# Making a weight tile's low part on GpSimd in one instruction of 1024 elements instead of two of 512

### What does this kernel compute?

```python
def _L0_ffn_ref(x, w_router, w_fc, w_proj):        # two experts, 512 -> 2048 -> 512, top-1
    ...
    h = jnp.einsum('nd,ehd->enh', x_flat, w_fc)
    a = jnp.square(jnp.where(h >= 0, h, 0.5 * h))
    expert_out = jnp.einsum('enh,edh->end', a, w_proj)
    ...
def _L1_xattn_ref(hidden_states, encoder_hidden_states, Wq, Wk, Wv, Wo, gq, gk):   # 16 heads of 128
    ...
    q = (hidden_states @ Wq).reshape(B, Sq, H, D)
    ...
    q = rmsnorm(q, gq)
    k = rmsnorm(k, gk)
    scores = jnp.einsum('bqhd,bkhd->bhqk', q, k) * scale
    attn = jax.nn.softmax(scores, axis=-1)
    out = jnp.einsum('bhqk,bkhd->bqhd', attn, v)
    ...
def _L1_ffn_ref(hidden_states, topk_idx, topk_weight, gate_weight, up_weight, down_weight):   # 16 experts, top-4
    ...
    gate = jax.lax.ragged_dot(xs, jnp.swapaxes(gate_weight, 1, 2), group_sizes)
    up = jax.lax.ragged_dot(xs, jnp.swapaxes(up_weight, 1, 2), group_sizes)
    h_act = jax.nn.silu(gate) * up
    down = jax.lax.ragged_dot(h_act, jnp.swapaxes(down_weight, 1, 2), group_sizes)
    ...
x = x + jnp.tanh(g_xattn[0]) * _L0_xattn_ref(ctx_1024, _layernorm(x, axis=-1), ...)   # state-space scan
x = x + jnp.tanh(g_ffn[0]) * _L0_ffn_ref(_layernorm(x, axis=-1), ...)
x = x + jnp.tanh(g_xattn[1]) * _L1_xattn_ref(_layernorm(x, axis=-1), ctx_1024, ...)
x = x + jnp.tanh(g_ffn[1]) * _L1_ffn_ref(_layernorm(x, axis=-1), ...)
```

### What does the change do?

GpSimd's loops for the front tiles of feed-forward, of the attention's first tiles and of the expert part call `front_low` (one instruction over 1024 elements) in place of two calls of `front_half` (512 each, of which the second one signals). These are 17 tiles made during feed-forward (15 of its own and the first two query tiles of the attention), two query tiles after it, and 42 expert tiles: 61. The tiles made during the scan keep their halves, and those of the later attention groups are made by `front_low` already.

```diff
--- before.py
+++ after.py
@@ -1544,12 +1544,10 @@
                     if n in (first, second):
                         front_half(i, n == second)
             for i in range(FC_AT + 1, Q_AT + 2):
-                front_half(i, 0)
-                front_half(i, 1)
+                front_low(i)
             pool.wait_ge(s_xn, 2 * TOK)
             for i in range(Q_AT + 2, Q_AT + 4):
-                front_half(i, 0)
-                front_half(i, 1)
+                front_low(i)
 
             def key_low(h):
                 pool.wait_ge(s_kh, h + 1)
```

### What did one profiled run look like?

One profiled execution on the slowest core, in us unless ns is written; L12 is line 12 of the kernel. 1 busy time (PEld: TensorE's weight loads), 2 busy tenths in 40 slices (PEclk: granted clock), 3 DMA queues, 4 the chain that ended last, 5 costly groups with the idle time before them and its releaser, 6 DMA issues.

```text
span 575.2 us, 8782 instructions; the slowest of 8 cores (567.8 to 575.2 us)
## 1 busy us (share of the span) xinstructions
PE 542.3 (94%) x3006; PEld 431.5 (75%) x3006; DVE 419.0 (73%) x661; ACT 344.9 (60%) x660; POOL 370.6 (64%) x259
## 2 busy tenths in 40 slices
PE   7899989987899999988999998989999999999997
PEld 4366544443588999866778887878999999999996
DVE  1779999898479789967878788855655655555564
ACT  3988667675457566555758686645555455455551
POOL 2599999896046465653786777617766767767661
PEclk9979989998999999999899999999999999999999
DMA  7484355631366789451242413115765665666540
GB/s 179 142 150 85 93 101 110 139 70 45 68 193 199 245 253 285 146 195 64 74 142 79 147 38 109 38 74 155 209 185 168 199 184 175 191 189 189 172 147 36
DMA packets 26300, 81.46 MB, mean 142 GB/s; under 512 B 3105, under 2 KB 5297, under 8 KB 26130
## 3 DMA queue, kind: packets, MB, share of 16 engines
q1 hardware_dynamic: 25664, 80.21, 48.7%
q10 hardware_dynamic: 594, 0.71, 0.5%
HBM read 79.74 MB, written 1.16 MB: 141 GB/s over the span
## 4 chain that ended last, share of the span: by engine, by line
PE 43%; DVE 7%; issue 3%; ACT 2%; POOL 0%; DVEq 0%; ACTq 0%
PE bank L278 42%; DVE p_lo L1411 1%; DVE arena L1378 1%; PE bank L717 1%; DVE nb L1367 1%; DVE k_parts L1338 1%; ACT f_hi L838 0%; DVE bn L1122 0%; PE bank L695 0%; POOL f_lo L1485 0%; DVE rr L1374 0%; DVE arena L1353 0%; DVE ssq_q L1344 0%; ACT p_hi L1070 0%; ACT xn_hi L866 0%
## 5 line engine op out<-in xcount | busy, mean ns | idle before, releaser
L1485 POOL TENSOR_TENSOR f_lo<-f_raw,f_hi 128x512 fp32r<-128x512 f32 x124 | 186.3, 1522 | 123.6 <-ACT f_hi L838 123.6
L278 PE MATMUL bank<-xn_hi,f_hi 128*128 128x256 f32 x472 | 133.2, 283 | 1.8 <-POOL f_lo L1485 1.1
L278 PE MATMUL bank<-xn_hi,f_lo 128*128 128x256 f32 x472 | 133.3, 283 | 0.0
L278 PE MATMUL bank<-xn_lo,f_hi 128*128 128x256 f32 x472 | 132.5, 283 | 0.0
L278 PE MATMUL bank<-b_hi,k_parts 128*128 128x512 f32 x304 | 107.3, 394 | 3.1 <-DVE k_parts L1285 2.5
L1118 DVE TENSOR_TENSOR b_lo<-arena,b_hi 128x512 fp32r<-128x512 f32 x76 | 83.2, 1095 | 36.8 <-ACT b_hi L844 36.6
L278 PEld LDWEIGHTS bank<-xn_hi,f_hi 128*128 128x128 f32 x472 | 90.2, 191 | 6.2 <-POOL f_lo L1485 1.3
L278 PEld LDWEIGHTS bank<-xn_lo,f_hi 128*128 128x128 f32 x472 | 89.8, 191 | 2.7
L278 PEld LDWEIGHTS bank<-xn_hi,f_lo 128*128 128x128 f32 x472 | 90.3, 191 | 0.0
L1221 DVE TENSOR_TENSOR_SCAN arena<-bank,arena 128x512 f32<-128x512 f32 x64 | 73.3, 1204 | 3.2 <-ACT bank L956 2.7
L838 ACT ACTIVATE f_hi<-f_raw 128x1024 fp32r<-128x1024 f32 x70 | 73.5, 1055 | 2.4 <-DMA f_raw<-w_fc 2.4
(11 more groups left out here) (213 smaller groups left out, 1050.6 us busy)
## 6 DMA issues: line engine op xcount, KB each, us to landing
arena<-w_back SPq DMA_DIRECT2D x46, 512.0 KB, 4.8
f_raw<-w_gu SPq DMA_DIRECT2D x44, 512.0 KB, 4.2
f_raw<-w_fc SPq DMA_DIRECT2D x16, 512.0 KB, 6.5
f_raw<-w_kv SPq DMA_DIRECT2D x8, 512.0 KB, 6.4
arena<-rk_dram SPq DMA_DIRECT2D x8, 512.0 KB, 6.8
f_raw<-w_q SPq DMA_DIRECT2D x8, 512.0 KB, 4.8
arena<-bc_dram SPq DMA_DIRECT2D x15, 256.0 KB, 5.2
arena<-bc_dram SPq DMA_DIRECT2D x16, 128.0 KB, 5.4
```

The lines of the kernel that those rows point to most:

```text
L278: ins = pe.matmul(out, w, m, start=first and n == 0, stop=last and n == len(terms) - 1)
L1485: ins = pool.tensor_tensor(lo[:, n], f_raw[:, i % RAWS, n], hi[:, n].bitcast(F32), ALU.subtract)
```

### How fast was the old version?

| what | us |
|---|---|
| median of 3 runs (lowest to highest) | 578.94 (578.53 to 590.16) |
| the profiled execution's own time | 577.21 |
| its span (the slowest of 8 cores; the fastest 567.8) | 575.2 |
| PE (TensorE matmul) busy | 542.3 (94%) |
| DVE (VectorE) busy | 419.0 (73%) |
| ACT (ScalarE) busy | 344.9 (60%) |
| POOL (GpSimd) busy | 370.6 (64%) |

### Did it help?

Change in run time: +2.2%.

The change makes the kernel slower: 590.78 us against 578.38 us, ratio 1.022 with a 95% interval of 1.018 to 1.026. So there are two things to explain: a cost of 2 to 3 us that is there on these chips too, and some 10 us more on the chip of the first comparison. The ratios of the later chips leave out executions in which one half of the chip was over 1% longer at a lower clock, which came with the kernel before as well (on the chip of the first four experiments 1 of 26 with the kernel before, 3 of 10 with the first two tiles merged, 2 of 10 with the expert tiles alone merged, none of 15 with the two other edits).

What follows compares the result with a forecast made beforehand. The prediction took TensorE to bound the kernel: 578.9 us before, plus about 1 us from feed-forward's 17 tiles and about 0 from GpSimd's saving, the expert part and attention's first tiles, gave 580 us, range 577 to 584.

Steps and rivals of the forecast that it cites:

- the change saves time on GpSimd that lies off the path: GpSimd, 61 tiles: 0.18 us saved a tile, 11 us in all, turning into idle time; about 0 us on the path.
- VectorE and GpSimd take turns, instruction by instruction: VectorE's b_lo waits for GpSimd's running instruction to end; about 1.1 us longer, some 2.25 us, with f_lo at 2.4 us.
- the expert part has room for it: Expert part: VectorE's 1.15 us of idle time a tile takes up the longer b_lo; nothing reaches TensorE.
- in feed-forward one longer wait replaces two shorter ones, for 0 to 0.12 us a tile: 17 tiles made in feed-forward: 0 to 0.12 us each, about 1 us in sum; nothing for attention's two first tiles.
- the strongest case against the forecast: Feed-forward's 17 tiles: VectorE's waits add about 0.8 us each, fully exposed, about 593 us; slower by over 2% given 0.05.

Runs made afterwards that it cites:

- the first four experiments: Against the kernel before: only feed-forward's first two tiles merged, 1.000; all but these merged, 1.0065; only expert tiles merged, 1.0003; feed-forward's tiles in four instructions, 1.0026.
- the two other edits: Against the kernel before: everything merged but feed-forward's first two tiles, ratio 1.0065; feed-forward's 17 tiles in four instructions of 256 elements, ratio 1.0026.

### Why was the prediction wrong?

The prediction was 580 us, with a range to 584; the time was 590.78 us (578.38 before). Point by point:

- **That the change saves time on GpSimd that lies off the path** was right. A tile takes 2.39 us in one instruction, and GpSimd's idle time before tiles grew to 177 us, all of it up to ScalarE's high part. The saving itself was larger than the 11 us forecast: GpSimd's busy time fell by 37.4 us, as a tile with a `b_lo` between its halves goes from 2.99 to 2.40 us, and the forecast compared undisturbed halves.
- **That VectorE and GpSimd take turns, instruction by instruction** was right for the expert part, to the number: `b_lo` was forecast at 2.25 us in the expert part and took 2.25 us; it ends 0.55 us after the GpSimd instruction during which it started. With GpSimd's instructions cut to 256 elements in feed-forward, its longest time there fell from 1.78 to 1.28 us. The Trainium skill, "SBUF — State Buffer", section "Who interferes with whom", says that VectorE instructions with two SBUF inputs contend with GpSimd's reads over a shared port; these rows agree, and show that the wait lasts to the end of the running instruction. But one reading behind the step was wrong: the `b_lo` of 0.67 us in the middle of feed-forward was taken for one beside a resting GpSimd, and GpSimd's two halves (before, core 7) were under way there:

```profile
228.24 4.42 POOL L1485 TENSOR_TENSOR f_lo<-f_raw,f_hi 128x512 fp32r<-128x512 f32 x2 [2.39 <-ACT f_hi L838]
```

The first of them took 2.72 us, with two VectorE instructions of 0.73 and 0.67 us inside it. Here it was GpSimd that was held up, by two instructions in a row and not by one.

- **That the expert part has room for it** was right. 42 of the 61 tiles lie there; with only these merged the time was 1.0003 of before (0.9981 to 1.0026), and the part took 181.7 us with or without.
- **That in feed-forward one longer wait replaces two shorter ones, for 0 to 0.12 us a tile** was the term that failed. Feed-forward from its first to its last hidden tile took 92.1 us before and 97.3 us on a core at full clock, 5.2 us or 0.3 us for each of 17 tiles. Another 1.1 us lies between the last hidden tile and the first score row, where the forecast had nothing. The sum of the waits does change little under some tiles (three VectorE instructions 3.20 us before, 3.55 us after), but two things count beside that. First, the long wait falls on `b_lo`, which stands ahead of `a_lo`, and TensorE needs both: in one such tile, `a_lo` started 2.39 us after `b_lo` began, not 1.30 us. Second, over the whole of feed-forward one longer wait did replace about two shorter ones, but it was longer than both. Taking each instruction of VectorE against its undisturbed time, 25 of them were over 0.2 us longer on core 7 before, and all of VectorE lost 17.9 us; on core 2 after, 15 of them were, and VectorE lost 28.7 us. That is some 0.6 us for each of the 17 tiles, where the forecast allowed 0 to 0.12 us. On another pair of cores, over 28 `b_lo` in feed-forward VectorE spent 28.1 us before and 39.4 us after, while its idle time before them fell only from 8.2 to 2.4 us: 11.3 us more work against 5.8 us of slack leaves 5.5 us for the path, by an estimate from these two groups alone (feed-forward was 6.9 us longer on the second core). The forecast had that VectorE was busy 23.51 of 25 us there, which leaves 1.49 us of slack for four or five tiles, and did not set the longer waits against it.

The two groups, VectorE by line and shape; before, core 1, 165 to 240 us, then after, core 3, 165 to 248 us:

```profile
L1118 DVE TENSOR_TENSOR b_lo<-arena,b_hi 128x512 fp32r<-128x512 f32 x28 | 28.1, 1003 | 8.2 <-ACT b_hi L844 8.0
```

```profile
L1118 DVE TENSOR_TENSOR b_lo<-arena,b_hi 128x512 fp32r<-128x512 f32 x28 | 39.4, 1406 | 2.4 <-ACT b_hi L844 2.3
```

- **That the clock stays as it was** was assumed without a word, and on cores where it fell that cost more than the waits. In the six executions of the changed kernel on the first chip, 28 of 48 cores kept a mean clock of 0.988 and took 578.7 us on average, against 572.2 us for the eight cores in the one profile of before: the waits, some 6.5 us. The other 20 cores had 0.939 and took 588.1 us, 9.4 us more. (The time moved by 12.4 us and not by the sum of 15.9, as the slowest core of before, at 575.2 us, was itself 3 us above the mean.) They came in pairs of neighbours, not the same ones each time, in five of the six executions, and since the time is that of the slowest core, a single pair sets it. The sixth execution, in which no core fell, took 585.53 us, 7.2 us over the median of before, and the other five 589.38 to 593.58 us. In the profile of after their granted clock stood at 0.81 from about 166 to 325 us, between TensorE's two levels of 1.2 and 2.4 GHz, and rose again in the middle of the attention.
- **That the time came near the strongest case against the forecast** (0.8 us for each of the 17 tiles, fully exposed: 593 us) is luck. VectorE lost some 0.6 us a tile, 0.3 us of it reached feed-forward's length, and the rest of the time came with the clock.

**The main cause, as far as it is shown:** VectorE's `b_lo` waits for a whole GpSimd instruction of 2.4 us instead of 1.3 us, and in feed-forward, where VectorE has too little slack, that reaches TensorE, whose waits for `a_lo` grew from 2.5 to 6.7 us at full clock. On the first chip that is about 7 of the 12.4 us, and a granted clock of 0.81 on some pairs of cores made the rest. The first part stands on every chip tried: 1.0043 (1.0013 to 1.0072), 1.0045 (1.0028 to 1.0062) and 1.0037 (1.0014 to 1.0059) for the whole change on two other chips, 1.0065 (1.0042 to 1.0089) on a further one with the first two tiles of feed-forward left in halves (1.0021 and 1.0013 for that on the two other chips, the latter not clear of 1), and 1.0003 (0.9981 to 1.0026) for the expert tiles alone. No run merged feed-forward's tiles alone; that the cost lies there follows from the expert tiles, which cost nothing clear of noise, and from the lengths of the stages. It goes with the clock, smaller where that is lower. By the mean clock of the half chip in the kernel before, the mean core lost 2.4 us at 0.954, 3.2 us at 0.966 and, with all but the first two tiles, 5.5 us at 0.980. That fits the trace of the change: in 80 us of feed-forward TensorE was idle for 0.02 us at 0.81 and for 5.2 us at full clock, where it had been 2.0 us before.

**What stays open:** what made the clock fall on the first chip, which is worth 9.4 us on a core and some 5 us of the median (590.78 against 585.53 us). The long fall to 0.81 came in five of six executions of the changed kernel and not in the profile of before. One of the six executions of the kernel before took 590.16 us, as long as those with a fall, and its clocks are not on record, so the fall may come without the change. On the three other chips the change (on one of them without the first two tiles) did not lower the mean clock of either half by more than 0.002 in the executions compared, and merging the first two tiles of feed-forward, just ahead of the fall, cost nothing by itself (ratio 1.000, 0.9987 to 1.0014). Nor does the trace tell a core that falls from one that does not: in the 15 us ahead TensorE was busy for 13.35 us on one and 13.36 us on the other. No later chip kept its clock in the kernel before, so whether the change causes the fall on a chip that does could not be tried.

### What carries over to other kernels?

Where GpSimd and VectorE both subtract two SBUF tiles, the length of one GpSimd instruction was here the longest time by which a VectorE instruction was held up, so a split that looks like pure overhead on GpSimd may be what keeps VectorE's queue moving; it mattered only in the stage where VectorE was nearly full, and a finer split (four of 256 elements) brought no gain (1.0026, 1.0008 to 1.0044). To price a longer wait, set the added busy time of the waiting engine over the stage against its idle time in that stage, and see which operand of the bounding engine stands behind the wait, instead of netting wait against wait by their number. And give the clock a line of its own in a forecast for eight cores: the time is that of the slowest core, and on a core at 0.81 for 160 us that cost 9.4 us, more than the waits of the change (6.5 us).

### What did the runs show of the hardware?

- The granted clock of TensorE has a value of 0.81 beside full speed, held for about 160 us on pairs of neighbouring cores on one chip. On another it comes and goes within feed-forward: with only the expert tiles merged, core 0 has 0.82 in 200 to 205 us, 1.00 in the next 5 us and 0.81 again in 215 to 220 us. At 0.81 the matmuls of 256 columns start every 0.13 us instead of 0.12 us. The Trainium skill, "TensorE: Matmul & The Clock Gate", section "Seeing it yourself", describes a peak-current limiter that takes a whole die to 13/16 of the clock (81.2%); the value agrees, but in the profile after cores 2 and 3 stayed at 1.00 while cores 0 and 1 of the same die fell, and here the measurement decides. The expert part, where TensorE is busy for 164 to 170 of 170 us on every core, ran at 0.99 to 1.00 in all eleven profiles.
- Within feed-forward a low clock and a late operand did not add up. In the same 80 us a core at 0.81 with 0.02 us idle got 455 recorded matmuls done, a core at 1.00 with 5.2 us idle 460, and the core before, at 1.00 with 2.0 us idle, 488.
- A VectorE instruction that started inside a GpSimd subtraction ended 0.55 us after it in the expert part, and GpSimd was held up in the same way: one half of 1.28 us took 2.72 us with two VectorE instructions inside it.
